# Linear attention: where the router's difference is computed, where the output additions stand, and which buffer holds the scores

**Profiler page.** One profiled execution on the slowest core, in us unless ns is written; L12 is line 12 of the kernel. 1 busy time (PEld: TensorE's weight loads), 2 busy tenths in 40 slices (PEclk: granted clock), 3 DMA queues, 4 the chain that ended last, 5 costly groups with the idle time before them and its releaser, 6 DMA issues. The chain is left out here.

```text
span 2438.4 us, 34195 instructions
## 1 busy us (share of the span) xinstructions
PE 2101.1 (86%) x11722; PEld 1176.3 (48%) x11723; DVE 1632.8 (67%) x2169; ACT 1064.7 (44%) x2036; POOL 599.9 (25%) x411
## 2 busy tenths in 40 slices
PE   0579898986799988999989999968898988879996
PEld 0245554543364434555545555544555655534443
DVE  8699999994133116878878984125666778848746
ACT  1266666663120003433434342213777888733321
POOL 0100000000111731010010000037576879900000
PEclk9989999997899998999999999988899999989989
DMA  2513131300300526255254322146111111140001
GB/s 99 203 44 132 34 124 42 122 27 28 123 1 0 194 105 237 86 199 195 95 178 163 103 95 76 62 174 193 47 40 39 39 42 50 40 130 18 18 18 35
DMA packets 115049, 222.38 MB, mean 91 GB/s; under 512 B 11760, under 2 KB 28656, under 8 KB 114928
## 3 DMA queue, kind: packets, MB, share of 16 engines
q1 hardware_dynamic: 95216, 152.58, 18.8%
q0 software_dynamic: 19712, 68.17, 8.1%
HBM read 140.89 MB, written 79.82 MB: 91 GB/s over the span
## 5 line engine op out<-in xcount | busy, mean ns | idle before, releaser
L1793 DVE TENSOR_TENSOR_SCAN v_h<-v_dA,bank 128x512 f32<-128x512 f32 x256 | 293.5, 1203 | 100.3 <-PE bank L1580 73.6
L1484 POOL TENSOR_TENSOR v_hC<-v_h,v_c 128x1024 f32<-128x1024 f32 x128 | 299.8, 2369 | 87.6 <-DVE v_h L1793 67.3
L1200 PE MATMUL bank<-wg,xgT 128*128 x640 | 211.9, 475 | 28.9 <-DMA wd<-in_WdT 28.9
L1221 PE MATMUL bank<-wd,hT 128*128 (+1 forms) x480 | 221.1, 596 | 9.4 <-DVE hT L1295 9.4
L1206 PE MATMUL bank<-wu,xgT 128*128 x640 | 203.0, 460 | 0.0
L1200 PEld LDWEIGHTS bank<-wg,xgT 128*128 128x128 f32 x640 | 125.1, 196 | 123.3 <-issue 74.8
L1711 ACT ACTIVATE v_dA<-v_delta,v_A 128x512 f32<-128x512 f32 x256 | 163.4, 711 | 0.7
L1257 ACT ACTIVATE xgT<-bank 128x512 f32<-128x512 f32 x80 | 47.8, 597 | 232.9 <-PE bank L1193 232.9
L655 ACT ACTIVATE prob<-bank,nmax 128x128 f32<-128x128 f32 (+3 forms) x256 | 131.3, 530 | 41.1 <-DVE nmax L731 41.0
L169 POOL TENSOR_TENSOR wka_p<-wka_eu,wka_f 128x512 f32<-128x512 f32 x28 | 38.2, 1364 | 435.5 <-ACT wka_eu L164 435.5
L1206 PEld LDWEIGHTS bank<-wu,xgT 128*128 128x128 f32 x640 | 115.9, 191 | 51.4 <-issue 0.7
(11 more groups left out here) (343 smaller groups left out, 4199.9 us busy)
## 6 DMA issues: line engine op xcount, KB each, us to landing
Xe_scratch<-zeros SPq DMA_DIRECT2D x16, 1280.0 KB, 11.8
xg<-Xe_scratch SPq DMA_DIRECT2D x80, 256.0 KB, 2.8
Ye_scratch<-ys SPq DMA_DIRECT2D x80, 256.0 KB, 2.0
v_c<-C_scratch SPq DMA_DIRECT2D x64, 256.0 KB, 3.2
wg<-in_WgT POOLq DMA_DIRECT2D x16, 704.0 KB, 5.8
wu<-in_WuT POOLq DMA_DIRECT2D x16, 704.0 KB, 7.0
wkb_f<-in_f SPq DMA_DIRECT2D x32, 256.0 KB, 2.8
wd<-in_WdT POOLq DMA_DIRECT2D x16, 512.0 KB, 7.4
```

The source lines that it names most:

```text
L1200: mm = pe.matmul(ps_g[p][:, 0:I], xgT[p][:, c, :], wg[:, bass.ds(par * GW + c * I, I)], start=c == 0, stop=c == NC - 1)
L1221: mm = pe.matmul(ps_y[:], hT[p][0:w, j, :], wd[0:w, bass.ds(par * DW + j * C, C)], start=j == 0, stop=j == len(IJ) - 1)
L1484: pool.tensor_tensor(hC[m % 2][:, two, :], h[m % 2][:, two, :], ring[m % RING][:].rearrange("p (o t) -> p o t", o=1).to_broadcast([P, 2, T ...
L1793: dve.tensor_tensor_scan(h[m % 2][:, c, :], dA[m % 2][:, c, :], ps_d[k % FILLS][:], 0.0, ALU.mult, ALU.add).then_inc(v_h, 1)
```

**Starting point.**

| what | us |
|---|---|
| median of 3 runs (2436.98 to 2444.53) | 2440.67 |
| the profiled execution | 2439.95 |
| its span | 2438.4 |
| first instructions of the linear attention, from the span's start | 2136 |
| 2250.00 to 2438.40: TensorE matmuls busy | 161.06 |
| the same stretch: VectorE busy | 109.98 |
| the same stretch: ScalarE busy | 45.63 |
| the same stretch: mean granted TensorE clock, share of full | 0.91 |
| a projection of 32 matmuls, 128x512, most places in this stage | 13.90 |
| the query and key projection of tile 2 and of tile 3 | 15.68, 16.65 |

**Computes.**

```python
x = silu(x_prev * conv_w[:, 0] + x * conv_w[:, 1])
q, k, v, g = silu(x @ Wq), x @ Wk, x @ Wv, x @ Wg
q, k = rotary(q), rotary(k)
logits = einsum('bhld,hdr->bhlr', v, router_w)          # r = 2 choices
scores = softmax(logits); onehot = one_hot(argmax(scores), 2)
norm = 1 / cumsum(onehot, axis=l)                        # where positive
q_exp = q * (scores * onehot) * norm ; k_exp = k * onehot
qk = tril(einsum('bhld,bhmd->bhlm', q_exp, k_exp) * HDK ** -0.5)
o = einsum('bhlm,bhmd->bhld', qk, v)
o = (o - mean(o)) / sqrt(var(o) + eps)
out = x_in + (silu(g) * o) @ Wout
```

**Patch.** The projection `d` and its weight are gone. VectorE multiplies the evicted values by the difference of the router's two rows, spread over the positions, and sums within each head, at the start of `attend`. The first two additions of `output(t - 1)` move: the first from behind the mixing to between its third and fourth row, the second from behind the sums for the mean to just behind the fourth row. The scores `dots` lie in the first 256 elements of position 0 of the tile's queries and keys, which are not read after the rotation; their own buffer and its clearing are gone. Two reciprocals write in place.

```diff
-    USES = ["v"] * L + ["d"] + ["k"] * L + ["g"] * L
-    VALUES, ROUTER, KEYS, GATES, END = 0, L, 1 + L, 1 + 2 * L, 1 + 3 * L
+    USES = ["v"] * L + ["k"] * L + ["g"] * L
+    VALUES, KEYS, GATES, END = 0, L, 2 * L, 3 * L
...
@@ def _(pe): project
-                        if USES[use] == "d":
-                            for l in range(L):
-                                for c in range(NC):
-                                    mm = pe.matmul(ps[:, l * HEADS:(l + 1) * HEADS], x[:, l * NC + c, :], w2[:, c, :],
-                                                   start=c == 0, stop=c == NC - 1)
...
@@ def _(act): evict
-                        if USES[use] == "d":
-                            ins = act.activation(dd[t % 3][:], ps[:, 0:L * HEADS], ACT.Copy)
...
@@ def _(dve): router
-                    do(dve.tensor_tensor(vw[:], wv[:], rd.rearrange("p (o c) -> p o c", o=1).to_broadcast([P, NC, C]),
-                                         ALU.mult))
-                    dve.tensor_reduce(w2[:].rearrange("p c h -> p (c h)"),
-                                      vw[:].rearrange("p c (h d) -> p (c h) d", d=HV), AX.X, ALU.add).then_inc(f_w2, 1)
...
@@ def _(dve): attend
+                    dots = QK[:, 0, 0:L * L * HEADS].rearrange("p (l m h) -> p l m h", l=L, m=L)
                     dve.wait_ge(f_pf, ZERO + t * END + KEYS)
-                    own(dve.tensor_scalar(K["sel"], dd[t % 3][:], 0.0, None, ALU.is_gt))
-                    dve.scalar_tensor_tensor(K["ad"], dd[t % 3][:], -1.0, dd[t % 3][:], ALU.mult, ALU.max).then_inc(f_d, 1)
+                    do(dve.tensor_tensor(vw[:], V[:], rd[:].rearrange("p (o c) -> p o c", o=1).to_broadcast([P, L, C]),
+                                         ALU.mult))
+                    do(dve.tensor_reduce(K["dd"], vw[:].rearrange("p l (h d) -> p (l h) d", d=HV), AX.X, ALU.add))
+                    own(dve.tensor_scalar(K["sel"], K["dd"], 0.0, None, ALU.is_gt))
+                    dve.scalar_tensor_tensor(K["ad"], K["dd"], -1.0, K["dd"], ALU.mult, ALU.max).then_inc(f_d, 1)
...
                     do(dve.tensor_tensor(o[:, 2, :], vw[:, 0, :], vw[:, 2, :], ALU.add))
+                    if t:
+                        add(t - 1, 0)
                     do(weighed(vw[:], 3, slice(0, 4)))
                     do(dve.tensor_tensor(vw[:, 0:2, :], vw[:, 0:2, :], vw[:, 2:4, :], ALU.add))
                     do(dve.tensor_tensor(o[:, 3, :], vw[:, 0, :], vw[:, 1, :], ALU.add))
                     if t:
-                        add(t - 1, 0)
+                        add(t - 1, 1)
...
                     for half in range(2):
                         own(dve.tensor_reduce(K["mu"][:, some[half]], part(o, half), AX.X, ALU.add))
-                    if t:
-                        add(t - 1, 1)
```

More of the change, by code:

```diff
@@ L1839, in linear_attention @@
     JT = T // P
-    USES = ["v"] * L + ["d"] + ["k"] * L + ["g"] * L
-    VALUES, ROUTER, KEYS, GATES, END = 0, L, 1 + L, 1 + 2 * L, 1 + 3 * L
-    ROW = [*range(L), 0, *range(L), *range(L)]
+    USES = ["v"] * L + ["k"] * L + ["g"] * L
+    VALUES, KEYS, GATES, END = 0, L, 2 * L, 3 * L
     f_in, f_g, f_sig, f_r, f_cv, f_xs, f_own, f_o, f_std, f_sc, f_d, f_st, f_var, f_out = (
@@ L1846, in linear_attention @@
                          "f_st", "f_var", "f_out"))
-    f_p, f_pf, f_w2, f_gp = (sem(n) for n in ("f_p", "f_pf", "f_w2", "f_gp"))
+    f_p, f_pf, f_c, f_gp = (sem(n) for n in ("f_p", "f_pf", "f_c", "f_gp"))
     f_wt = [sem(f"f_wt{j}") for j in range(4)]
@@ L1865, in linear_attention @@
         taps = sb("f_taps", [P, NC, 2], stack=st)
-        w2 = sb("f_w2t", [P, NC, HEADS], stack=st)
+        rd = sb("f_rd", [P, C], stack=st)
         eps = sb("f_eps", [P, 1], stack=st)
-        dd = [sb(f"f_dd{j}", [P, L * HEADS], stack=st) for j in range(3)]
         tiny = {n: sb(f"f_{n}", [P, L * HEADS], stack=st) for n in
-                ("ad", "sel", "sc_", "cnt", "rc", "fl", "mu", "var_", "std_", "rs")}
+                ("dd", "ad", "sel", "sc_", "cnt", "fl", "mu", "var_", "std_")}
         earlier = sb("f_earlier", [P, L, L, HEADS], stack=st)
-        dots = sb("f_dots", [P, L, L, HEADS], stack=st)
         ps_p, ps_t, ps_w = psum[0:4], psum[4:6], psum[6:8]
         rr = o[:, 0:2, :]
-        rd = oT[:, 0, :]
         halves = vw[:].rearrange("p l c -> p (l c)")
@@ L1904, in _ @@
             def _(pool):
-                pool.memset(dots[:], 0.0).then_inc(f_w2, 1)
-                pool.memset(earlier[:], 1.0).then_inc(f_w2, 1)
+                pool.memset(earlier[:], 1.0).then_inc(f_c, 1)
                 for l in range(L - 1):
                     if l == 0:
-                        pool.wait_ge(f_w2, ZERO + 2)
-                    pool.memset(earlier[:, l, l + 1:, :], 0.0).then_inc(f_w2, 1)
+                        pool.wait_ge(f_c, ZERO + 1)
+                    pool.memset(earlier[:, l, l + 1:, :], 0.0).then_inc(f_c, 1)
                 for t in range(JT):
@@ L1926, in project @@
                         i = t * END + use
[L1927 to L1931, removed]
+                        if t == 0 and use % L == 0:
+                            pe.wait_ge(f_wt[use // L], ZERO + 16)
                         if i >= 4:
@@ L1934, in project @@
                         ps = ps_p[i % 4]
-                        if USES[use] == "d":
-                            for l in range(L):
-                                for c in range(NC):
-                                    mm = pe.matmul(ps[:, l * HEADS:(l + 1) * HEADS], x[:, l * NC + c, :], w2[:, c, :],
-                                                   start=c == 0, stop=c == NC - 1)
[L1940 to L1943, removed]
+                        w, l = {"v": wv, "k": wqk, "g": wg}[USES[use]], use % L
+                        for c in range(NC):
+                            mm = pe.matmul(ps[:], x[:, l * NC + c, :], w[:, c, :], start=c == 0, stop=c == NC - 1)
                         mm.then_inc(f_p, 1)
@@ L1994, in evict @@
                             act.wait_ge(f_o, ZERO + (t - 1) * 2)
-                        ps, l = ps_p[i % 4], ROW[use]
-                        if USES[use] == "d":
-                            ins = act.activation(dd[t % 3][:], ps[:, 0:L * HEADS], ACT.Copy)
-                        elif USES[use] == "k":
+                        ps, l = ps_p[i % 4], use % L
+                        if USES[use] == "k":
                             act.activation(qk[t % 3][:, l, 0:DK], ps[:, 0:DK], ACT.Silu)
@@ L2102, in router @@
                     own(dve.memset(eps[:], EPS))
-                    do(dve.tensor_tensor(rd, rr[:, 1, :], rr[:, 0, :], ALU.subtract))
-                    dve.wait_ge(f_wt[0], ZERO + 16)
-                    do(dve.tensor_tensor(vw[:], wv[:], rd.rearrange("p (o c) -> p o c", o=1).to_broadcast([P, NC, C]),
-                                         ALU.mult))
-                    dve.wait_ge(f_w2, ZERO + L + 1)
-                    dve.tensor_reduce(w2[:].rearrange("p c h -> p (c h)"),
-                                      vw[:].rearrange("p c (h d) -> p (c h) d", d=HV), AX.X, ALU.add).then_inc(f_w2, 1)
+                    do(dve.tensor_tensor(rd[:], rr[:, 1, :], rr[:, 0, :], ALU.subtract))
                 def attend(t):
                     V, QK = v[t % 3], qk[t % 3]
+                    dots = QK[:, 0, 0:L * L * HEADS].rearrange("p (l m h) -> p l m h", l=L, m=L)
                     dve.wait_ge(f_pf, ZERO + t * END + KEYS)
-                    own(dve.tensor_scalar(K["sel"], dd[t % 3][:], 0.0, None, ALU.is_gt))
-                    dve.scalar_tensor_tensor(K["ad"], dd[t % 3][:], -1.0, dd[t % 3][:], ALU.mult, ALU.max).then_inc(f_d, 1)
+                    do(dve.tensor_tensor(vw[:], V[:], rd[:].rearrange("p (o c) -> p o c", o=1).to_broadcast([P, L, C]),
[3 more added lines that the diff above has]
+                    dve.scalar_tensor_tensor(K["ad"], K["dd"], -1.0, K["dd"], ALU.mult, ALU.max).then_inc(f_d, 1)
                     own.sync()
@@ L2133, in attend @@
                                          .to_broadcast([P, L, L, HEADS]), ALU.is_equal))
+                    if t == 0:
+                        dve.wait_ge(f_c, ZERO + L)
                     do(dve.tensor_tensor(same, same, earlier[:], ALU.mult))
                     do(dve.tensor_reduce(K["cnt"], same.rearrange("p l m h -> p l h m"), AX.X, ALU.add))
-                    own(dve.reciprocal(K["rc"], K["cnt"]))
+                    own(dve.reciprocal(K["cnt"], K["cnt"]))
                     for l in range(L):
@@ L2144, in attend @@
                                              AX.X, ALU.add))
-                    do(dve.tensor_tensor(dots[:], dots[:], same, ALU.mult))
+                    do(dve.tensor_tensor(dots, dots, same, ALU.mult))
                     dve.wait_ge(f_sc, ZERO + t * 3 + 1)
-                    do(dve.scalar_tensor_tensor(K["fl"], K["sc_"], float(HK) ** -0.5, K["rc"], ALU.mult, ALU.mult))
-                    do(dve.tensor_tensor(dots[:], dots[:], K["fl"].rearrange("p (l o h) -> p l o h", l=L, o=1)
```

(6 more changed lines are left out.)

**Predicted.** TensorE was to set the linear-attention stage's pace until the last tile, then VectorE's last-tile work and the final projection. 23 to 25 less 4.6 plus about 2.5 gave 21 to 23 us gained: 2419 us, between 2411 and 2430.

**Outcome.** New time over old: 0.9904, so faster.

The changed kernel takes 2415.89 us (median of 5 runs, 2412.83 to 2423.54) against 2440.67 us before. The ratio is 0.9904, with a 95% interval of 0.9886 to 0.9921, that is 19 to 28 us less. The profiled execution has a span of 2414.2 us (2415.74 us by its own time) against 2438.4 us before.

What follows compares the result with a forecast made beforehand.

Steps and rivals of the forecast that it cites:

- TensorE paces the stage up to the third tile: Linear-attention stage: TensorE runs nearly without a gap, VectorE idles 29.68 us before third mixing, which starts about 25 us earlier.
- The forecast's lower value: Third tile's mixing: starts 23 us earlier, instead of about 25 us, if the clock gives little back.
- its own terms: Before third mixing: narrow matmuls 10.5 and 4.2 us, most of 4.5 us of clock, some 6.2 us in output(0).
- Only the last tile's product and reduction cost: VectorE: 2.29 us each per tile; first three tiles' 4.6 us fall into idle time, the last tile's lie on the path.
- VectorE had set the end in every tile: Losing case: all four products and reductions, 18.4 us, on the path, about 2459 us; slower by over 0.3% had chance 0.03.
- VectorE's waits for the additions of output: Third and last tiles: waits for additions, 1.4 to 2.5 us, go; counted as about 2.5 us in the sum.
- The additions inside the mixing: output(0): 3.06 us wait and slow matmuls (10.11 instead of about 6.9 us) go, some 6.2 us; as much in output(1).
- The forecast's sum: Whole gain: 23 to 25 us at third mixing, less 4.6, plus about 2.5 us of waits: 21 to 23 us.

**Why the prediction was right.**

**The main cause.** The stage is the linear attention, from VectorE's first convolution instruction to the end of its last addition to the residual. The third mixing is where VectorE starts to mix the values of the third of four tiles, the last gating where it multiplies the last tile's result with the gate, and output(t) is TensorE's transposing and final projection of tile t. The gain is TensorE's: the router's difference left it. With that alone, the additions at their old places, the linear-attention stage took 270.98 us, against 291.45 us before and 270.82 us with the whole change, and the kernel took 2424.38 us against 2440.35 us (ratio 0.9933, 0.9912 to 0.9953). Up to the third tile's mixing it gave 22.19 us (207.43 to 185.24 from the stage's start). Its parts add up from TensorE's timelines: 14.7 us for the four groups of 32 narrow matmuls of 16 columns that made the difference (in three tiles the projection behind starts 3.49 us after the group does, in the last tile 4.18 us), 4.5 us of low clock in the projections behind two of them (15.68 and 16.65 us, 13.90 us without), and 3.0 us of low clock in the second half of output(0) (10.11 us, 7.13 us without the narrow groups), 22.2 us by that sum. These last 3.0 us are not the router's alone: with only the additions moved and the narrow groups kept, they went as well, the third mixing came 8.93 us earlier and the stage took 282.11 us. About 3.4 of these 8.93 us came from narrow groups and projections that ran faster in that execution, not from the additions. The gains of the two edits therefore do not add up: 22.19 and 8.93 us each alone, 25.24 us together.

**TensorE paces the stage up to the third tile: right.** The forecast was that the third mixing starts about 25 us earlier; it started 25.24 us earlier. VectorE still waited 13.80 us for TensorE there, so its added work was hidden up to that point. The forecast's lower value, 23 us if the clock gives little back, does not follow from its own terms: without the 4.5 us of clock they come to 20.9 us.

**Only the last tile's product and reduction cost: right.** The forecast was 4.6 us for the product and reduction by which VectorE now makes the difference. With the difference computed in tile 0 only, so that three products and reductions were left out, the third mixing stayed where it was (182.27 us), and the stretch from there to the last gating became 4.64 us shorter. If VectorE had set the end in every tile, 13.9 us would have gone.

**VectorE's waits for the additions of output, about 2.5 us to go: close.** The stretch from the third mixing to the last gating grew by 1.66 us with the change, which is the 4.6 us less 3.0 us of waits.

**The additions inside the mixing, 6.2 us in output(0): the size close, the cause half right.** The forecast took a wait of 3.06 us for the first addition and 3.2 us of slow matmuls behind it, and let both go with the move. From its first projection to the gates behind it, output(0) took 20.11 us before and 14.30 us after, 5.8 us less. But the slow matmuls did not need the move: with the difference on VectorE and the additions at their old places, the wait came back, and the matmuls behind it took 7.13 us at full clock. Beside the router's move, the additions' places are worth 3.05 us at the third mixing and 1.0 us in VectorE's waits. The forecast's sum counted the 3 us of clock once, so its 25 us came out.

**The missing term: the clock at the end.** The forecast let the last stretch, from the last gating to the end, stay as it was; it grew from 20.30 to 23.25 us, and 16 transposes and 32 final matmuls took 3.92 and 16.15 us instead of 3.60 and 13.97 us. With the additions inside the mixing, TensorE ends the projections of output(2) early, has nothing to do for 6.31 us, and comes back at half clock. That made the stage's gain 20.63 us, just under the 21 to 23 us of the forecast's sum (25.24 less 1.66 and 2.95). The busy times by stretch show it (stretch: us, busy us of PE, PEld, DVE, ACT and POOL with counts, granted clock, DMA share, GB/s). After the change, the last transposes and the final projection:

```profile
2387.20:2391.80 4.60, 3.88 (x16) 3.12 (x17) 1.05 (x1) 2.39 (x4) 0.00 (x0) 0.50 0.55 153
2391.80:2408.00 16.20, 16.15 (x32) 6.78 (x32) 2.06 (x3) 0.00 (x0) 0.00 (x0) 0.86 0.00 0
```

And with the additions at their old places, where TensorE is idle for 2.50 us only:

```profile
2400.60:2404.00 3.40, 2.18 (x17) 1.76 (x17) 1.09 (x1) 2.17 (x4) 0.00 (x0) 1.00 0.86 243
2404.00:2418.00 14.00, 13.95 (x32) 5.94 (x32) 2.08 (x4) 0.00 (x0) 0.00 (x0) 1.00 0.00 0
```

The granted clock is 0.50 of full, 1.2 GHz, through the transposes in the first pair, and 1.00, 2.4 GHz, in the second. The same places in all eight profiled executions (idle time ahead of the last transposes, the 16 transposes in one row or in two groups of 8, their granted clock, the final 32 matmuls):

| kernel | idle us | transposes us | clock | final matmuls us |
|---|---|---|---|---|
| before | 2.50 | 3.60 | 0.57 | 13.97 |
| after | 6.31 | 3.92 | 0.50 | 16.15 |
| after, a second execution | 6.38 | 3.92 | 0.50 | 16.08 |
| before, additions moved | 6.69 | 3.91 | 0.50 | 15.77 |
| after, difference in tile 0 only | 6.78 | 3.79 | 0.54 | 13.97 |
| after, additions back at their old places | 2.50 | 1.09, 1.06 | 1.00 | 13.97 |
| after, additions back in the last tile only | 2.50 | 1.09, 1.06 | 1.00 | 13.97 |
| after, TensorE filled in the last tile | 0.80 | 1.09, 1.07 | 1.00 | 13.97 |

Behind 6.31 us or more the transposes were slow every time, and the final matmuls in three of four executions. Behind 2.50 us the transposes were slow once in three. Two runs tie the low clock to the idle time: useless matmuls in TensorE's idle stretches brought the final matmuls to 13.97 us and the stage to 267.34 us, and the additions put back in the last tile alone brought 13.97 us and 267.55 us. So in the changed kernel the moved additions gain 3.05 us at the third mixing and 1.0 us on VectorE and lose 3.9 us at the end, 3.5 us of it by the clock and 0.4 us in the two multiplications with the gate: 270.98 us without them, 270.82 us with them. On idle time, the Trainium skill says the like on its page "TensorE: Matmul & The Clock Gate", section "HAM oscillation — how this bites in real kernels": idle gaps between bursts of matmuls that are long enough send the engine back to the low clock, and the next burst begins cold. The traces here agree for the transposes behind 6.31 us or more; the final matmuls, at 13.97 us in one of those four executions, show that the low clock can be over sooner.

**What stays open.** The stage's gain is 20.6 us, and the whole kernel's 19 to 28 us. With the stage's gain alone the kernel would have come to 2420.0 us, against a forecast of 2419 us; in the profiled executions another 3.5 us lie ahead of the stage, which the forecast did not have. Why the end was fast behind 6.78 us of idle time in one execution, and slow in the transposes behind 2.50 us in the kernel before, was not found. The stage began between 2137.88 and 2149.60 us in the eight profiled executions, in code that no kernel here changes, and no run was made on that. Differences of 3 us in the stage are therefore read from the traces, one or two executions each, and not from whole times: the kernel with the additions back in the last tile was measured at 0.9909 of the kernel before, as was the changed kernel beside it, and the kernel with the useless matmuls took 2415.90 us in its one run, as the changed kernel did. Whole times put the move of the additions on top of the router's at 2424.38 against 2415.89 us, more than the stage shows, with intervals that overlap. The scores' new place was not run by itself; scaling them by the mask took 0.42 us in both traces.

**What to carry over.**

Narrow matmuls are dear on an engine that sets the pace: 32 of 16 columns took 3.5 us where 32 of 512 columns take 13.9 us. Where an engine with idle time can do the same work from data it already has, only what lies behind the last hand-over is paid for. Ask what the relieved engine does next: if it finishes early and then waits for the last link of the chain, it may come back at half clock, and the place of a release that helps in the middle tiles can cost as much in the last. Measure a stage by marks of its own when the rest of the kernel varies by more than the effect.

**What was not expected of the hardware.**

TensorE's clock fell behind narrow matmuls though the profile shows no idle time of the engine there. Before the change, by stretches, the narrow group of the third tile and the projection behind it:

```profile
2255.60:2259.00 3.40, 3.40 (x33) 3.40 (x32) 0.00 (x0) 0.60 (x1) 0.00 (x0) 1.00 0.00 0
2259.00:2274.50 15.50, 15.50 (x34) 6.72 (x34) 6.62 (x12) 5.28 (x9) 0.00 (x0) 0.89 0.00 0
```

Busy for 3.40 of 3.40 us at full clock, then a granted clock of 0.89 over the next 15.5 us. It did not happen each time: in the eight narrow groups of two kernels, the projection behind was slow three times (15.68, 16.65 and 15.68 us) and took 13.98 us the other five. Without narrow groups it was never slow: all 24 such projections in the six other profiled executions took 13.90 us. What in the narrow groups lowers the clock was not tested. An idle stretch does not always cost either: behind the same wait of 3.06 us in output(0), 16 matmuls took 10.11 us in one kernel and 7.13 us in another.
